# A gated cross-attention and mixture-of-experts block on one core: another opening, other step tables for chunks 0 and 1, and an end in two halves

## The chip, the cores and the metric

The kernel runs on one core of a Trainium2 chip. The metric is device time in microseconds (us). The engines that matter are TensorE (PE, with its weight loads shown as PEld), VectorE (DVE), ScalarE (ACT), GpSimd (POOL), and SyncE (SP), which here only issues transfers. Each engine works through its own instruction list in order, and semaphores order the engines among each other.

## The reference, cut to what matters

```python
# x: (32, 128, 128); layer_idx: (128,), one matrix number of 32 for each position
def _L0_xattn_ref(x, layer_idx, weight):
    w = weight[layer_idx]
    return jnp.einsum('bsd,sod->bso', x, w)
def _L0_ffn_ref(x, router_W, router_b, sW1, sb1, sW2, sb2, eW1, eb1, eW2, eb2):   # E = 15, K = 3
    shared = jax.nn.relu(xt @ sW1 + sb1) @ sW2 + sb2
    probs = jax.nn.softmax(xt @ router_W + router_b, axis=-1)
    top_p, top_i = jax.lax.top_k(probs, K)
    cw = zeros.at[rows, top_i].set(top_p)
    h = jax.nn.relu(jnp.einsum('nd,edh->neh', xt, eW1) + eb1)
    ye = jnp.einsum('neh,ehd->ned', h, eW2) + eb2
    return shared + jnp.einsum('ned,ne->nd', ye, cw)
x = x + jnp.tanh(g_xattn[0]) * _L0_xattn_ref(_layernorm(x), itok, ctx)
x = x + jnp.tanh(g_ffn[0]) * _L0_ffn_ref(_layernorm(x), ...)
```

All 15 experts and the shared one are computed for every token; the router's weight of an expert that is not chosen is zero.

## The kernel before, in words

**Tiling.** The 4096 tokens are worked in 8 chunks of 512. A chunk covers 16 positions of all 32 sequences, as 4 tiles of 128 tokens. Each chunk passes through three stages. Stage A is the first layer norm (`stats1`, `means1`, `rsqrt1`, `shift1`, `norm1`), a transpose (`transpose_xn`, `copy_xnT`), and `cross`: one 128x128 matrix per position, picked by index, multiplies that position's 32 tokens, and `add_cross` adds the result to x. Stage B is the second layer norm, a transpose, a split of the normalized input in a high and a low part (`hi_x2`, `lo_x2`), the router (`router`, `shift_logits`, `exps`, `probabilities`, `top_three`, `gates`) and the transposed gates (`transpose_gates`, `copy_gates`). Stage C is the experts, 16 steps u of one expert each (u = 0 is the shared one).

**One step of stage C.** PE multiplies into one of four z banks (`first`, three products of 512 columns: high by high, high by low, low by high). DVE takes max with the bias and multiplies by the gate (`scale`, writes `t_all`); the shared expert has no gate. ACT makes the high part `t_hi`, and POOL or DVE the low part `t_lo`. Five steps later (`LAG`) PE adds the second layer's three products into `y_bank` (`second`). `finish_y` adds a term for the biases of the second layer (`off_rows`), then ACT copies y, PE transposes it, DVE adds it to x (`add_y`) and SP stores it. `first` of step u waits for `scale` of step u - 4, since there are four z banks.

**Order.** Every engine's list is written out by hand. Stages A and B of later chunks are put between the steps of the current one by tables (`A_USUAL`, `B_USUAL`, and for chunk 0 `A_FIRST`, `B_FIRST`). In chunk 0 the first-norm statistics of chunks 3 to 7 are taken too (`LATE_STATS`). Chunks 1 to 4 run in a loop of two chunks a turn, 5 to 7 are written out.

**Opening.** All loads are issued by SP, the 32 matrices (2 MB, `ctx_raw`) in four transfers. PE transposes them four at a time into z banks, ACT and DVE copy them out to `ctxT` (L779, L1067). The first chunk's `cross_first` reads its matrices straight from `ctxT` at an address in a register, against a zero-padded input. The matrices of the second chunk and all later ones are copied to `ctx_of_pos` by one transfer per position, issued by SP (`gather`, L273). The weights are split in a high part (ACT, L785) and a low part (DVE L1099, POOL L403). The bias term is computed (`offsets`, L616 to L628) before chunk 0's steps. The gates are written to a scratch tensor in DRAM and read back spread over all partitions (`write_gates`, `spread_gates`); for the first six experts of chunk 0 PE spreads them instead (`spread_directly`) and ACT copies them (`copy_spread`, L739).

## Time and profile before

| what | us |
|---|---|
| median of the 3 runs | 266.29 (265.63 to 267.07) |
| span of the profiled execution | 264.0 |
| what lies between that span and the median | 2.29 |
| PE busy | 237.7 (90%) |
| DVE busy | 198.2 (75%) |
| POOL busy | 150.5 (57%) |
| ACT busy | 135.6 (51%) |

The profile shows one execution; its time is counted from its first instruction to its last. Of PE the busy time says little by itself, because products overlap: what counts is where it stands still, and at which granted clock it runs. The whole program falls into three parts: an opening up to the first expert product at about 39.6 us, chunk 0's steps up to 71.6, and seven chunks with a short end behind them.

### The profile page before, as it was taken

How to read it: one execution, taken by the hardware profiler on the slowest of the kernel's cores; microseconds unless marked ns; L12 is line 12 of the kernel's file. 1: busy time of each engine (PE TensorE's matmuls, PEld its weight loads, DVE VectorE, ACT ScalarE, POOL GpSimd, SP SyncE). 2: the span in 40 equal slices, each digit the busy share in tenths (PEclk: the TensorE clock that was granted, in tenths of full speed). 3: DMA queues.
4: the chain of work that ended last, by engine and by line, in shares of the span. 5: the costliest groups of instructions: out<-in, count | busy, mean ns of one | idle time of the engine just before them, and what ended most of it. 6: DMA issues, size and time to landing. Idle time of an engine off the chain costs nothing.

```text
span 264.0 us, 5117 instructions
## 1 busy us (share of the span) xinstructions
PE 237.7 (90%) x1297; PEld 191.5 (73%) x1297; DVE 198.2 (75%) x556; ACT 135.6 (51%) x259; POOL 150.5 (57%) x128
## 2 busy tenths in 40 slices
PE   0886559897999999999999999999999989999992
PEld 0786547665877888788878887888888868887881
DVE  4356885999996988698859976997698868766641
ACT  1454407834565377537752775277537544444430
POOL 5106332656765468546853685369547855675760
PEclk9998555997999999999999999999999999999999
DMA  6999923930993069706960696059406911770101
GB/s 169 240 273 227 212 81 95 322 108 13 344 312 94 12 188 351 258 12 192 363 235 9 175 369 245 8 171 367 176 15 206 357 66 44 260 338 2 41 1 40
DMA packets 32423, 46.14 MB, mean 175 GB/s; under 512 B 3833, under 2 KB 26394, under 8 KB 29458
## 3 DMA queue, kind: packets, MB, share of 16 engines
q1 hardware_dynamic: 32016, 45.77, 55.2%
q10 hardware_dynamic: 386, 0.13, 0.3%
q8 instruction: 8, 0.13, 0.2%
q14 instruction: 13, 0.11, 0.1%
HBM read 36.21 MB, written 2.34 MB: 146 GB/s over the span
## 4 chain that ended last, share of the span: by engine, by line
PE 59%; DVE 14%; POOL 7%; issue 7%; SPq 5%; ACT 4%; DMA 2%; ACTq 0%; DVEq 0%; POOLq 0%
PE y_bank L441 9%; PE z L441 9%; PE y_bank L442 9%; PE y_bank L443 8%; PE z L443 8%; PE z L442 8%; POOL t_lo L426 6%; DVE t_all L989 2%; PE att_bank L470 2%; ACT xn L686 2%; SPq L317 2%; DVE bn L842 2%; DMA x_sb<-in_x 2%; DVE shift L858 1%; PE flip_bank L495 1%
## 5 line engine op out<-in xcount | busy, mean ns | idle before, releaser
L426 POOL TENSOR_TENSOR t_lo<-t_all,t_hi 128x512 fp32r<-128x512 f32 x96 | 125.6, 1316 | 76.4 <-ACT t_hi L755 67.4
L755 ACT ACTIVATE t_hi<-t_all 128x512 fp32r<-128x512 f32 x128 | 79.4, 628 | 91.7 <-DVE t_all L989 81.9
L989 DVE SCALAR_TENSOR_TENSOR t_all<-z,neg_b1T,gates_all 128x512 f32<-128x512 f32 x120 | 87.6, 745 | 26.1 <-PE z L443 22.5
L441 PE MATMUL z<-x_hi,w_hi 128*128 128x512 f32 x128 | 54.9, 429 | 0.0
L441 PE MATMUL y_bank<-t_hi,w_hi 128*128 128x512 f32 x128 | 51.8, 404 | 1.3 <-ACT y_sb L731 1.3
L443 PE MATMUL z<-x_hi,w_lo 128*128 128x512 f32 x128 | 51.5, 402 | 0.0
L442 PE MATMUL y_bank<-t_lo,w_hi 128*128 128x512 f32 x128 | 51.1, 399 | 0.0
L442 PE MATMUL z<-x_lo,w_hi 128*128 128x512 f32 x128 | 51.0, 399 | 0.0
L443 PE MATMUL y_bank<-t_hi,w_lo 128*128 128x512 f32 x128 | 50.8, 397 | 0.0
L998 DVE TENSOR_TENSOR t_lo<-t_all,t_hi 128x512 fp32r<-128x512 f32 x32 | 25.7, 802 | 7.1 <-ACT t_hi L755 6.9
L390 POOL TENSOR_TENSOR rstd<-var_eps,minus_half 128x4 f32<-128x4 f32 x16 | 17.1, 1066 | 24.4 <-DVE var_eps L853 14.5
L441 PEld LDWEIGHTS y_bank<-t_hi,w_hi 128*128 128x128 f32 x128 | 24.1, 188 | 8.7 <-ACT y_sb L731 2.1
L686 ACT ACTIVATE xn<-x_sb,shift,rstd 128x128 f32<-128x128 f32 (+1 forms) x64 | 27.4, 483 | 4.7 <-DVE shift L858 4.7
L443 PEld LDWEIGHTS z<-x_hi,w_lo 128*128 128x128 f32 x128 | 24.6, 192 | 6.1
L441 PEld LDWEIGHTS z<-x_hi,w_hi 128*128 128x128 f32 x128 | 24.7, 193 | 5.6 <-issue 1.0
L443 PEld LDWEIGHTS y_bank<-t_hi,w_lo 128*128 128x128 f32 x128 | 24.3, 190 | 5.9
L442 PEld LDWEIGHTS y_bank<-t_lo,w_hi 128*128 128x128 f32 x128 | 24.4, 190 | 5.5
L442 PEld LDWEIGHTS z<-x_lo,w_hi 128*128 128x128 f32 x128 | 24.8, 194 | 4.2
L591 PE MATMUL z<-ident,gates_all 128*128 128x128 f32 x32 | 7.0, 398 | 7.7 <-DMA gates_all<-in_ctx 7.7
L591 PEld LDWEIGHTS z<-ident,gates_all 128*128 128x128 f32 x32 | 6.0, 212 | 8.3 <-issue 6.6
L961 DVE SCALAR_TENSOR_TENSOR out_sb<-small_bank,scales,x_sb 128x512 f32<-128x512 f32 x8 | 5.9, 741 | 5.1 <-PE small_bank L582 5.0
L511 PE MATMUL small_bank<-router_parts,x_hi 128*128 128x32 f32 x32 | 7.6, 263 | 2.3 <-ACT x_hi L708 1.5
(102 smaller groups left out, 243.1 us busy)
## 6 DMA issues: line engine op xcount, KB each, us to landing
gates_all<-gates_scratch SPq DMA_DIRECT2D x15, 1024.0 KB, 7.3
gates_all<-gates_scratch SPq DMA_DIRECT2D x8, 1280.0 KB, 7.4
ctx_of_pos<-ctxT SPq DMA_DIRECT2D x112, 64.0 KB, 4.9
gates_all<-gates_scratch SPq DMA_DIRECT2D x7, 512.0 KB, 4.3
gates_all<-in_ctx SPq DMA_DIRECT2D x4, 512.0 KB, 8.1
out_dram<-out_sb SPq DMA_DIRECT2D x32, 64.0 KB, 1.7
x_sb<-in_x SPq DMA_DIRECT2D x4, 384.0 KB, 9.2
gates_all<-in_L_ffn_eW SPq DMA_DIRECT2D x1, 960.0 KB, 6.4
```

The costliest lines, as they stand in the source:

```text
L390: pool.tensor_tensor(rstd, veps, minus_half[:, 0:veps.shape[-1]], ALU.pow).then_inc(rsd, 1)
L426: pool.tensor_tensor(t_lo[n][:, :], t[n], t_hi[n][:, :].bitcast(F32), ALU.subtract).then_inc(t_lo_made_pool, 1)
L441: nc.tensor.matmul(ps_out, wh, xh, start=start, stop=False)
L442: nc.tensor.matmul(ps_out, wh, xl, start=False, stop=False)
L443: return nc.tensor.matmul(ps_out, wl, xh, start=False, stop=stop)
L511: nc.tensor.matmul(small_bank[:, i * 2 * NE:(i + 1) * 2 * NE], x2_hi[p][:, sl], router_parts[:, :, :].rearrange("p h e -> p (h e)"), start ...
L591: mm = nc.tensor.transpose(z[m % Z_BANKS][:, i * P:(i + 1) * P], ctx_raw[:, m * TILES + i, :], ident[:, :])
L686: last = nc.scalar.activation(dst[:, i, :], x_sb[:, at, :].rearrange("p a d -> p (a d)"), ACT.Identity, bias=nmr[:, own], scale=rstd[:, own])
L755: nc.scalar.activation(t_hi[n][:, :], t[n], ACT.Copy).then_inc(t_hi_made, 1)
L961: nc.vector.scalar_tensor_tensor(out_sb[p][:, :, :].rearrange("p i d -> p (i d)"), small_bank[:, :], scales[:, 1:2], x_of(c), ALU.mult, AL ...
L989: nc.vector.scalar_tensor_tensor(t[n], z[u % Z_BANKS][:, :], neg_b1T[:, u:u + 1], gates_all[:, u - 1, :], ALU.max, ALU.mult).then_inc(t_re ...
L998: nc.vector.tensor_tensor(t_lo[n][:, :], t[n], t_hi[n][:, :].bitcast(F32), ALU.subtract).then_inc(t_lo_made_dve, 1)
```

## The change

The loop is gone, all 8 chunks are written out. From chunk 2 on the tables are the same as before. What differs:

- **Loads.** A partition now takes 8 whole rows of the matrices (4 KB in one piece) instead of one row of each matrix; the copies out of the z banks undo the permutation with a stride. x of chunk 0 is issued by ACT, of chunk 1 by SP between the third and the fourth matrix transfer. The two tanh inputs are loaded behind the matrices, and ACT's list begins with the tanh. w1 and w2 come in halves.
- **Picks by register.** For chunk 0 DVE copies 8 of the 16 matrices from `ctxT` to `ctx_of_pos` and ACT the other 8, for chunk 1 ACT copies all 16, each 128x128 with the source address in a register. SP's `gather` starts with chunk 2.
- **Fillers.** `keep_awake` is 30 transposes of the identity ahead of the matrices, 14 behind the first cross, and 2 more.
- **First chunk in halves.** Cross, add, second norm, transpose and split of chunk 0 run for two tiles at a time. The first norm of chunks 0 and 1 and the second of chunk 0 are on DVE.
- **z ahead of gates.** The products of steps 0 to 4 and the cross of chunk 1 stand before `transpose_gates(0)`.
- **Weights.** The low parts are split in small pieces over POOL and DVE and partly put inside chunk 0's steps. The bias term is computed at steps 11 to 15 of chunk 0, and its product is first in the sum of y instead of last (second in line for chunk 0).
- **Tables.** Chunk 0 and 1 have their own. First-norm statistics are taken three chunks ahead (chunk 2 in chunk 0, 3 and 4 in chunk 1, then one each).
- **Shared t** (max with the bias for u = 0) is an ACT instruction with Relu. DVE makes 3 of 16 low parts instead of 4, POOL 13 instead of 12. The addition of epsilon moves from DVE to POOL.
- **Gates** are spread in five groups; only four experts go through PE in chunk 0.
- **End.** The last y is copied, transposed, added and stored in two halves, the second stored by ACT.

```diff
-    LATE_STATS = {3: 2, 4: 4, 5: 6, 6: 9, 7: 11}
+    LATE = dict(stats1=9, means1=10, rsqrt1=11, shift1=15)
+    Y_COPY = LAG - 2
-    GROUP = [range(0, 2), range(2, 6), range(6, 10), range(10, E)]
+    GROUP = [range(0, 2), range(2, 4), range(4, 8), range(8, 11), range(11, E)]
-    DVE_LO = [1, 5, 9, 13]
+    def dve_lo(c):
+        return [0, 1, 5] if c == 0 else [11, 13, 15] if c == LAST else [2, 10, 13]
...
+                rows = ctx_w.rearrange("m o d -> (m o) d")[n * ROWS * P:(n + 1) * ROWS * P, :]
+                sp.dma_start(ctx_raw[:, n, :, :].rearrange("p j d -> p (j d)"),
+                             rows.rearrange("(p j) d -> p (j d)", j=ROWS)).then_inc(ctx_loaded[n], 16)
+                if n == CTX_LOADS - 2:
+                    load_x(sp, 1)
+            sp.dma_start(scales_in[:, 0:1], g_xattn.partition_broadcast(P)).then_inc(scales_loaded, 16)
...
+            gather(2, range(0, 10))
+            write_gates(0)
+            spread_gates(0, range(DIRECT, DIRECT + 1))
+            sp.wait_ge(w1_lo_dve, len(W1_LO_DVE))
+            sp.wait_ge(w1_lo_pool, len(W1_LO_POOL))
+            spread_gates(0, range(DIRECT + 1, len(GROUP)))
+            gather(2, range(10, POS))
+            for c in range(4, NCHUNK):
+                load_x(sp, c)
...
+            pe.wait_ge(ident_made, 2)
+            keep_awake(30, y_bank)
...
+            cross_first(0)
+            cross_first(1)
+            keep_awake(14, z[3])
+            transpose_first(0)
...
+            transpose_first(1)
+            first_two()
+            first(0, 2)
+            first(0, 3)
+            cross(1)
+            first(0, 4)
+            transpose_gates(0)
...
+                    if c == 0 and u == NE - 1:
+                        transpose_offsets()
...
+            act.wait_ge(scales_loaded, 32)
+            nc.scalar.activation(scales[:, :], scales_in[:, :], ACT.Tanh).then_inc(scales_ready, 1)
...
+            def pick(c, n):
+                return nc.scalar.activation(ctx_of_pos[c][:, n, :],
+                                            ctxT[:, bass.ds(at[c * POS + n - 2 * TILES], 1), :].rearrange("p a o -> p (a o)"),
+                                            ACT.Copy)
...
+                nc.scalar.activation(t[0], z[0][:, :], ACT.Relu, bias=biasT[:, 0, E:NE]).then_inc(t0_ready, 1)
...
+                    if c == 0 and u == 15:
+                        split_offsets()
```

The first place is ACT's list from the last copy of the matrices to the exponentials of chunk 0. Before, the copies (L779) are followed by the zero-padded input, the tanh, the weights' high parts, the norms and the split.

```order
L779 ACTIVATE ctxT<-z 128x512 x2
L800 ACTIVATE t_all<-flip_bank 128x4x32 x4
L803 ACTIVATE scales<-scales_in 128x2
L785 ACTIVATE w_hi<-gates_all 128x1024 x2
L686 ACTIVATE xn<-x_sb,shift,rstd 128x128 x4
L785 ACTIVATE w_hi<-w_raw 128x1024
L700 ACTIVATE xnT<-flip_bank 128x512
L686 ACTIVATE xn<-x_sb,shift,rstd 128x128 x4
L708 ACTIVATE x_hi<-flip_bank 128x512
L785 ACTIVATE w_hi<-w_raw 128x1024
L712 ACTIVATE exps_sb<-logits 128x60
```

Now the same stretch holds 24 picks (L855): 8 before the first high part, 6 behind `copy_xnT` (L745), and 10 between the second half of the split (L751) and the exponentials (L762).

```order
L834 ACTIVATE ctxT<-z 128x128x4 x2
L855 ISA
L855 ACTIVATE ctx_of_pos<-ctxT 128x128
...
L839 ACTIVATE w_hi<-gates_all 128x512
L745 ACTIVATE xnT<-y_bank 128x512
...
L751 ACTIVATE x_hi<-flip_bank 128x256
L839 ACTIVATE w_hi<-gates_all 128x512
L751 ACTIVATE x_hi<-y_bank 128x256
...
L762 ACTIVATE exps_sb<-logits 128x60
```

The norms of this stretch have left ACT, the other weights' high parts stand behind the exponentials, and the picks stand in their place. (`gates_all` is the buffer that holds the raw w1 and the raw matrices until the gates need it.)

The second place is PE's list at the end of chunk 0's steps, and where the transpose of the bias term stood before (L628, in the opening, between the router and the cross of chunk 1).

```order
L511 MATMUL small_bank<-router_parts,x_hi 128x32
L513 MATMUL small_bank<-router_parts,x_lo 128x16
L628 MATMUL z<-ident,off_blocks 80x128
L470 MATMUL att_bank<-ctx_of_pos,xnT 32x128 x16
L525 MATMUL flip_bank<-ident,gates_tok 112x128 x4
L441 MATMUL z<-x_hi,w_hi 128x512
```

```order
L582 MATMUL y_bank<-t_hi,w_hi 128x512
L583 MATMUL y_bank<-t_hi,w_lo 128x512
L584 MATMUL y_bank<-t_lo,w_hi 128x512
L638 MATMUL small_bank<-ident,off_blocks 80x128
L555 MATMUL z<-x_hi,w_hi 128x512
L556 MATMUL z<-x_lo,w_hi 128x512
```

The transpose (L638) now stands between the last product of step 15 of chunk 0 and the first product of chunk 1 (L555).

The third place is DVE's list around steps 3 to 5 of chunk 0: before, with a late chunk's statistics (L842, L849, L853) at nearly every step.

```order
L989 SCALAR_TENSOR_TENSOR t_all<-z,neg_b1T,gates_all 128x512
L849 BN_AGGR mean_var<-bn 128x2 x4
L853 TENSOR_SCALAR var_eps<-mean_var 128x4
L989 SCALAR_TENSOR_TENSOR t_all<-z,neg_b1T,gates_all 128x512
L842 BN_STATS bn<-x_sb 128x6 x4
L901 TENSOR_TENSOR logits<-small_bank,router_bias 128x60
```

```order
L1114 SCALAR_TENSOR_TENSOR t_all<-z,neg_b1T,gates_all 128x512
L1135 TENSOR_TENSOR w_lo<-w_raw,w_hi 128x512
L930 BN_STATS bn<-x_sb 128x6 x4
L1114 SCALAR_TENSOR_TENSOR t_all<-z,neg_b1T,gates_all 128x512
L1020 SCALAR_TENSOR_TENSOR shift<-mean_var,rstd 128x4
L937 BN_AGGR mean_var<-bn 128x2 x4
```

The statistics shown in the second piece are the only ones of a first norm in chunk 0's steps (chunk 2's), the addition of epsilon has left DVE, and pieces of the weights' low parts (L1135) have come in.

## Rows read from the trace of the kernel before

**Rows 1.** Stretches: length, busy time of PE, PEld, DVE, ACT, POOL; clock; DMA share, GB/s.

```profile
6.60:13.20 6.60, 5.49 (x24) 4.87 (x25) 2.12 (x9) 3.00 (x7) 1.03 (x1) 1.00 0.97 240
...
60.00:67.00 7.00, 5.79 (x21) 4.70 (x22) 6.76 (x27) 2.97 (x5) 4.10 (x5) 0.76 0.20 52
67.00:71.60 4.60, 4.60 (x22) 3.70 (x20) 4.57 (x14) 2.50 (x6) 3.34 (x4) 1.00 1.02 347
71.60:99.10 27.50, 27.18 (x155) 21.49 (x154) 23.23 (x61) 15.83 (x32) 16.80 (x14) 1.00 0.51 161
99.10:125.60 26.50, 26.50 (x155) 21.37 (x154) 21.60 (x57) 15.58 (x32) 17.00 (x15) 1.00 0.62 205
...
258.10:264.00 5.90, 0.88 (x5) 0.42 (x4) 0.75 (x1) 0.60 (x1) 0.00 (x0) 0.98 0.18 44
```

**Rows 2.** Waits of PE from 100 us on: total, times, longest.

```profile
PE y_bank L441 <- ACT y_sb L731: 1.3, 2, 0.9
```

**Rows 3.** Opening in order of time: start, length, engine, line, instruction, count, idle before.

```profile
15.38 4.16 SPq L252 DMA_DIRECT2D x_sb<-in_x  x4
...
15.40 0.69 DVE L1067 COPY ctxT<-z 128x512 f32<-128x512 f32 x1 [1.24 <-PE z L591]
...
15.46 0.78 ACT L800 ACTIVATE t_all<-flip_bank 128x128 f32<-128x128 f32 x4
...
20.96 19.02 SPq L273 DMA_DIRECT2D ctx_of_pos<-ctxT  x26
...
24.34 1.01 POOL L390 TENSOR_TENSOR rstd<-var_eps,minus_half 128x4 f32<-128x4 f32 x1 [2.59 <-DVE var_eps L1009]
...
35.53 0.25 ACT L712 ACTIVATE exps_sb<-logits 128x60 f32<-128x60 f32 x1 [3.36 <-DVE logits L910]
...
38.84 1.10 PE L525 MATMUL flip_bank<-ident,gates_tok 128*112 128x128 f32 x4 [2.78 <-DVE gates_tok L951]
...
42.13 0.60 ACT L739 ACTIVATE gates_all<-y_bank 128x512 f32<-128x512 f32 x1 [0.95 <-PE y_bank L568]
```

**Rows 4.** ACT's 512-column instructions by shape: busy, mean ns, idle before.

```profile
L755 ACT ACTIVATE t_hi<-t_all 128x512 fp32r<-128x512 f32 x128 | 79.4, 628 | 91.7 <-DVE t_all L989 81.9 <-DVE shift L858 7.6 <-DVE t_all L978 1.7
...
L708 ACT ACTIVATE x_hi<-flip_bank 128x512 fp32r<-128x512 f32 x8 | 4.7, 584 | 1.3 <-PE flip_bank L495 1.3
```

**Rows 5.** DVE in order of time, opening and chunk 0.

```profile
38.23 0.29 DVE L948 CAST gates_tok<-gates_tok 128x60 fp32r<-128x60 f32 x2
...
58.74 1.41 DVE L948 CAST gates_tok<-gates_tok 128x60 fp32r<-128x60 f32 x2
...
68.15 0.86 DVE L842 BATCH_NORM_STATS2 bn<-x_sb 128x6 f32<-128x128 f32 x4
...
69.64 0.37 DVE L849 BATCH_NORM_AGGREGATE mean_var<-bn 128x2 f32<-128x6 f32 x4
...
70.05 1.08 DVE L853 TENSOR_SCALAR var_eps<-mean_var 128x4 f32<-128x4 f32 x1
...
71.70 0.71 DVE L858 SCALAR_TENSOR_TENSOR shift<-mean_var,rstd 128x4 f32<-128x4 f32 x1
...
73.00 0.67 DVE L998 TENSOR_TENSOR t_lo<-t_all,t_hi 128x512 fp32r<-128x512 f32 x1
...
73.60 0.74 DVE L989 SCALAR_TENSOR_TENSOR t_all<-z,neg_b1T,gates_all 128x512 f32<-128x512 f32 x1
```

**Rows 6.** PE in order of time: a product at the low clock, the first of chunk 1.

```profile
62.79 0.63 PE L442 MATMUL y_bank<-t_lo,w_hi 128*128 128x512 f32 x1
...
71.60 0.40 PE L441 MATMUL z<-x_hi,w_hi 128*128 128x512 f32 x1
```

**Rows 7.** The end in order of time.

```profile
258.36 0.60 ACT L731 ACTIVATE y_sb<-y_bank 128x512 f32<-128x512 f32 x1 [3.00 <-PE y_bank L574]
...
259.70 0.75 DVE L961 SCALAR_TENSOR_TENSOR out_sb<-small_bank,scales,x_sb 128x512 f32<-128x512 f32 x1 [5.01 <-PE small_bank L582]
...
260.48 1.72 SPq L310 DMA_DIRECT2D out_dram<-out_sb  x4
```

More of the change, by code:

```diff
@@ new lines, in _ @@
+            for n in range(len(W2_LO_POOL)):
+                lo_w2(n)
+            for n in range(4, len(W1_LO_POOL)):
+                lo_w1(n)
+            for c in range(NCHUNK):
+                for u in range(NE):
+                    for f, at_step in plan(c):
+                        if at_step.get("rsqrt1") == u:
+                            rsqrt1(f)
+                        if at_step.get("rsqrt2") == u:
+                            rsqrt2(f)
+                    if not on_dve(c, u):
+                        low(c, u)
@@ L658, in experts @@
[L658 to L666 removed]
+                        if at_step.get("transpose3") == u:
+                            transpose_gates(f)
@@ new lines, in _ @@
+            copy_ctx(0)
+            copy_ctx(2)
+            copy_xnT(0)
+            copy_ctx(4)
+            copy_ctx(6)
+            act.wait_ge(ctx_copied_act, CTX_BANKS // 2)
+            act.wait_ge(ctx_copied_dve, CTX_BANKS // 2)
+            for i in range(TILES):
+                for q in (2, 3):
+                    last = pick(0, TILES * q + i)
+                last.then_inc(picked_act, 1)
+            hi_w1(0, 4)
+            copy_xnT(1)
+            for n in range(0, 6):
+                pick(1, n)
@@ new lines, in _ @@
+            hi_first(0)
+            hi_w1(4, 8)
+            hi_first(1)
+            for n in range(6, POS):
+                last = pick(1, n)
+            last.then_inc(picked_second, 1)
+            exps(0)
+            shared_t(0)
+            hi_t(0, 0)
+            hi_w2(0, 8)
+            copy_gates(0)
+            copy_spread(1)
+            hi_w1(8, 16)
+            for c in range(NCHUNK):
+                for u in range(NE):
+                    if c > 0 and u == 0:
+                        shared_t(c)
+                    if c > 0 or u > 0:
+                        hi_t(c, u)
+                    if c == 0 and u in (1, 2):
+                        copy_spread(u + 1)
+                    if c == 0 and u == 1:
+                        hi_w2(8, 16)
+                    for f, at in plan(c):
@@ L828, in _ @@
-            with act.Fori(0, LOOPS) as k:
-                for r in (1, 2):
-                    experts((k, r), plan((k, r)))
-            for n, c in enumerate(TAIL):
-                experts(c, plan(c, len(TAIL) - n))
-            copy_y(c)
+                    if u == Y_COPY and c > 0:
+                        copy_y(c - 1)
+            act.wait_ge(y_added, (LAST + 1) * NE)
+            act.wait_ge(y_transposed, LAST)
+            for half in range(2):
+                own = slice(half * HALF, half * HALF + HALF)
+                nc.scalar.activation(y_sb[:, own], y_bank[:, own], ACT.Copy).then_inc(y_copied, 1)
@@ new lines, in _ @@
+            if on_dve(LAST, NE - 1):
+                low(LAST, NE - 1)
+            for half in range(2):
+                dve.wait_ge(y_transposed, LAST + half + 1)
+                if half == 0:
+                    dve.wait_ge(out_stored[LAST % 2], 16 * Q * (LAST // 2))
+                own = slice(half * HALF, half * HALF + HALF)
+                bank = [small_bank, flip_bank][half]
+                nc.vector.scalar_tensor_tensor(out_sb[LAST % 2][:, 2 * half:2 * half + 2, :].rearrange("p i d -> p (i d)"),
+                                               bank[:, own], scales[:, 1:2], tiles_of(LAST, 2 * half, 2), ALU.mult,
+                                               ALU.add).then_inc(out_ready, 1)
```

1310 lines of the change are left out of this document (684 added, 626 removed).

## The prediction, written before the result was known

> **What bounds the kernel now.** I read the stretches first, to see where PE is full. From 99.10 us PE is busy for all of a chunk's 26.50 us at the full granted clock, and for 27.18 of 27.50 in chunk 1 [rows 1]. DVE, ACT and POOL are at 21.6, 15.6 and 17.0 there. So from chunk 2 on only PE's own work counts, and the change leaves that alone: 96 products of 512 columns and the same transposes, router and cross. Then I read PE's waits behind 100 us: 1.3 us in two waits for the copy of y, and no more ahead of the end [rows 2]. The time to be had lies ahead of 71.60, where chunk 1's first product starts [rows 6], and behind 258.10.
>
> In the opening the reader is to see a chain in which PE hardly matters: the last matrix is copied at 15.40 + 0.69 = 16.1; the exponentials of chunk 0 end at 35.8; PE transposes its gates from 38.84; the first gate that went through PE is copied at 42.13 + 0.60 = 42.7 [rows 3]. In chunk 0 the chain of waits runs through DVE, whose last scaling of that chunk ends at 73.60 + 0.74 = 74.3 [rows 5]. Between 60 and 67 DVE is busy for 6.76 of 7.00 us and PE for 5.79, at a mean clock of 0.76 [rows 1].
>
> **The change part by part,** on the clock of the profiled execution (span 264.0; the median is 2.29 higher, and I add that at the end).
>
> *All matrices copied: 16.1 before, 16.0 now.* What lies ahead of the last matrix is 32 matrices and 8 pieces of x of 64 KB each, 2.6 MB. While loading, the chip moved 240 GB/s with the DMA engines 0.97 busy, and 347 GB/s when it spread gates in longer pieces [rows 1]. With a start near 2 us this gives 9.5 to 12.9; I take 11.0, since the pieces are now longer. The tanh inputs come behind it (11.3), and ACT's first compute instruction waits for them. A load of indices into registers is bounded by nothing and by SP's own gap of 1.4 us (from 15.38 + 4.16 to 20.96) [rows 3]; I take 1.4. Then five 512-column copies at 0.58 to 0.63 [rows 4]: 16.0. The fillers lie beside the loads. So the faster load is eaten by ACT's order, and this step gains nothing.
>
> *From there to the exponentials: 19.7 us before, 10.2 now.* Gone are the second layer norm's trip over ACT, half of every instruction's width, and DVE's and POOL's long weight pieces in between. A pick is not in the trace. From below: ACT copies four 128-column blocks out of PSUM in 0.78 us, 0.20 each; from above: SP's register-addressed transfers, 26 in 19.02 us, 0.73 each [rows 3]. I take 0.30, near the ACT row, with something for the SBUF source (0.63 against 0.58 at 512 columns [rows 4]) and for the register step. Eight picks bring 18.4, the second half of the cross 19.1, add and statistics of two tiles 20.2, POOL's addition (0.2, not shown, between nothing and one power) and its power at 1.01 [rows 3] 21.4, normalizing on DVE 21.9, transpose 22.3. ACT, with a weight piece, `copy_xnT`, six picks and the half splits, is ready at 22.9; low half 23.3, router 24.6, logits 25.8. The last ten picks end at 25.9, so two chains meet; the exponentials end at 26.2.
>
> *From the exponentials to the first gate: 6.9 before, 5.6 now.* Probabilities, top three and gates keep their 3.0 us (35.78 to 38.84). Transposes 0.8 (1.10 at the low clock), the parts 0.6, spread 0.4, copy 0.6, semaphores 0.2 follow. Before, the unneeded copy and the first z product stood in between. So 31.8 against 42.7: 10.9 us gained.
>
> *Chunk 0 on DVE: 31.6 before, 25.1 now.* A late chunk's statistics cost 0.86 + 0.37 + 1.08 + 0.71 = 3.0 in the rows [rows 5], 2.7 without overlap; undisturbed turns are shorter, I take 2.2. Five go (11.0), chunk 2's comes in for 1.3. Two low parts fewer at 0.6 each. Added: three weight pieces of 512 columns at 0.65 (the low part's 0.67), 0.8 for splitting the bias term, 1.1 for chunk 1's second statistics. That is 31.6 - 9.7 - 1.2 + 3.8 = 24.5, and 0.6 for waiting on ACT's late w1 piece. DVE ends at 56.9.
>
> *PE behind it.* Before, PE entered chunk 1 at 71.60, 2.7 us ahead of DVE's end. Now it may not: the transpose of the bias term stands at the end of its chunk 0 and waits for DVE's split, which stands behind the last scaling. Queued behind it are all of chunk 1's products, and DVE, ACT and POOL wait for those. So PE starts chunk 1 at 57.1 and, with 26.5 us of work, chunk 2 at 83.6, against 99.10: 15.5 gained. From this I take off 1.0 for the clock: a product at the low clock lasts 0.63 instead of 0.40 [rows 6], and 0.23 on the first four or five products is 1.0. I take off another 1.0 for SP: between chunk 0's and chunk 1's gates it must issue 14 gathers at 0.73 and 16 pieces of x, and the gates of chunk 1 come behind them in its list.
>
> *Later chunks.* POOL's 13th low part, ACT's shared t and the later statistics lie beside PE's 26.5; POOL would stand at about 19 to 20 us of 26.5, and if it were the bound it would cost what it exceeds. The y wait of 1.3 [rows 2] goes, since ACT now copies y one step sooner and the bias product, no longer in front of the copy, comes after. Its cover is the product of step 5 (three products, 0.7 us) over a copy of 0.6; without it, 0.1 to 0.6 a chunk.
>
> *The end.* Copy 0.60, add 0.75 [rows 7] and the transposes between them are done in halves; the second half is ready about 0.5 earlier, and as many transfers follow on two queues.
>
> Sum: 15.5 - 1.0 - 1.0 + 1.3 + 0.5 = 15.3; 264.0 - 15.3 = 248.7, and with 2.29 **251.0 us**.
>
> **A rule against it.** DVE's cast of the gates takes 0.29 us in the opening and 1.41 in chunk 0, where POOL is at work [rows 5]. The change gives POOL more to do beside DVE in chunk 0: two weight pieces behind the gates, two more later, and 13 low parts. The Trainium skill, "SBUF — State Buffer", section "Who interferes with whom", says that the port pair both share is locked for a whole instruction, and that a DVE instruction with two SBUF inputs contends too. By that rule about eight more DVE instructions of chunk 0 could each be held. The trace's cast agrees.
>
> **The rivals.**
> - *DVE held by POOL in chunk 0.* For it: the cast, 1.12 longer. Against: the addition of epsilon, held as well (1.08), leaves DVE. Eight instructions at half that price cost 4.4 us: 255.
> - *SP late with chunk 1's gates.* SP's pieces of x took 4.16 / 4 = 1.04 each in the crowded opening [rows 3]. At that price instead of about 0.45, 16 of them cost 9 us more, of which PE's first five steps of chunk 1, 7 us that need no new gate, cover some 4: 5 us, 256. Against: the DMA engines are not crowded then.
> - *The clock stays low.* For it: it fell after DVE's hold near 60 us [rows 1]. If the opening's products and the first 14 of chunk 1 run low, 0.23 x 14 = 3.2: 254.
> - *A faster opening.* Matrices at 9.5, registers for nothing, and neither wait nor low clock behind: 2.9 + 2.0 less, 246.
> - *Picks at SP's price.* 0.43 more on 24 picks, all in ACT's list ahead of the exponentials: 10.3, so 261.
> - *Slower than before.* The same mechanism, alone: the picks on ACT. It decides from 0.30 + (15.3 + 1.3) / 24 = 0.99 us a pick; at 1.05 the time is 269. Against it stand ACT's own row and PE, which reads its 16 matrices by register without a visible price.
> - *That the change does not do what it says* would be the fillers alone, and is the clock's rival.
>
> **How the numbers follow.** My forecast (249 to 253.5) 0.36; faster opening 0.17; SP 0.15; clock 0.13; POOL 0.12; picks at SP's price 0.05; slower 0.02. The range 245.5 to 258.5 holds the first five but for the ends of each and leaves out the picks. About 0.5% (1.3 us) is what a measurement of this kernel can tell from no change. All cases but the last and a late tail of the picks are faster by more: 0.96; the rest 0.02 and 0.02.
>
> **What would show it.** Right: picks of about 0.3 us from start to start; the exponentials' end near 26, the first gate near 32; no statistics but one in chunk 0's DVE; PE waiting at the bias term's transpose; chunks of 26.5 us, and 0 us for the copy of y. Wrong: the last matrix copied well before or after 16, gate transfers as what DVE waits for in chunk 1, or a chunk from 2 on longer than 26.5.

## The result, and the profile after

The changed kernel takes 264.54 us in the median of 20 executions (262.21 to 267.21), the kernel before 266.03 (265.34 to 267.19): a ratio of 0.9916 with an interval of 0.9895 to 0.9938. It is 0.8% faster, where 251.0 was forecast and 245.5 to 258.5 given as the range. The time is 13.5 us above the forecast. The ratios leave out executions more than 1.5% above the fastest of their kernel (two of these 20, two of the four of e2 below), which the medians include. The profiled execution has a span of 261.2 us and took 263.0, 1.5 under the median.

The page of the profile after shows little of that by itself: the share of PE rises only to 91%, and its clock row has low places between 7 and 26 us, near 40 us and near 70 us (a digit of the row below is a slice of 6.5 us, in tenths of the full clock).

```profile
PE 236.8 (91%) x1339; PEld 191.0 (73%) x1339; DVE 187.3 (72%) x546; ACT 140.4 (54%) x277; POOL 164.3 (63%) x159
...
PEclk9857997999899999999999999999999999999999
```

To see where the gain went I read the milestones of the forecast from the timeline of this execution and set them beside the sum:

| step | forecast | measured | difference |
|---|---|---|---|
| all matrices copied | 16.0 | 19.25 | +3.25 |
| from there to the exponentials' end | 10.2 | 10.1 | -0.1 |
| from there to the first gate copied | 5.6 | 5.6 | 0 |
| from there to DVE's end of chunk 0, the bias split with it | 25.1 | 33.4 | +8.3 |
| from there to PE's first product of chunk 1 | 0.2 | 0.2 | 0 |
| chunk 1 | 28.5 | 30.1 | +1.6 |
| from chunk 2's first product to the end of the span | 163.1 | 162.6 | -0.5 |
| span | 248.7 | 261.2 | +12.5 |

Two terms hold nearly all of it: the matrices and, above all, chunk 0. The forecast took 99.10, a boundary of [rows 1], for the start of chunk 2 before the change; its first product stood at 98.94 there, and now it stands at 98.60. So nearly all that the new opening gave was used up by then, and 2.5 of the 2.8 us between the two spans come from behind that point.

**The opening.** The rows are from the timeline of the changed kernel (start and length in us, engine, line, operation; in brackets the idle time ahead of it and what ended it). They answer to [rows 3].

```profile
9.03 0.87 DVE L930 BATCH_NORM_STATS2 bn<-x_sb 128x6 f32<-128x128 f32 x4 [6.06 <-DMA x_sb<-in_x]
...
11.25 0.20 ACT L848 ACTIVATE scales<-scales_in 128x2 f32<-128x2 f32 x1 [6.70 <-DMA scales_in<-in_g_ffn]
...
12.98 1.09 ACT L834 ACTIVATE ctxT<-z 128x512 f32<-128x512 f32 x2 [1.52 <-issue]
...
13.14 1.11 PE L448 MATMUL flip_bank<-ident,xn 128*128 128x128 f32 x4 [4.80 <-DVE xn L950]
...
18.56 0.69 DVE L959 COPY ctxT<-z 128x512 f32<-128x512 f32 x1 [1.87 <-PE z L434]
...
19.44 1.71 ACT L855 ACTIVATE ctx_of_pos<-ctxT 128x128 f32 x8 [1.14 <-DVE ctxT L959]
...
21.65 3.08 PE L645 MATMUL z<-ident 128*128 128x128 f32 x14
...
29.08 0.25 ACT L762 ACTIVATE exps_sb<-logits 128x60 f32<-128x60 f32 x1 [0.63 <-DVE logits L1048]
...
34.33 0.60 ACT L805 ACTIVATE gates_all<-flip_bank 128x512 f32<-128x512 f32 x1 [0.65 <-PE flip_bank L594]
```

The reader is to see two engines that wait for each other through their own lists. ACT's first copy starts at 12.98, as forecast: the scales, then 1.52 us for the registers. But PE waited too, 4.80 us for a tile of x whose statistics stand on DVE behind the landing at 9.03. After that its transposes ran at half clock (1.11 for four), and each of the last four copies waited for them. Picks cost 1.71 / 8 = 0.21 us, less than the 0.30 taken.

**Chunk 0.** PE's and DVE's waits between the first gate and chunk 1 (us in total, times, longest):

```profile
PE small_bank L517 <- issue: 2.6, 1, 2.6
PE z L555 <- DVE t_all L1114: 2.4, 2, 2.0
PE small_bank L638 <- DVE off_blocks L1147: 1.9, 1, 1.9
PE flip_bank L496 <- ACT xn L734: 1.3, 1, 1.3
...
DVE t_all L1114 <- PE z L557: 4.2, 3, 1.8
DVE w_lo L1129 <- ACT w_hi L839: 1.4, 1, 1.4
DVE t_lo L1123 <- ACT t_hi L826: 1.2, 1, 1.2
```

And the windows of that stretch (length, busy time of PE, weight loads, DVE, ACT, POOL, then granted clock, DMA share, GB/s):

```profile
34.26:68.70 34.44, 26.02 (x154) 20.07 (x154) 25.29 (x77) 18.81 (x35) 21.98 (x22) 0.95 0.50 156
...
55.00:62.00 7.00, 7.00 (x73) 5.95 (x72) 4.45 (x21) 1.94 (x4) 4.61 (x4) 1.00 0.29 82
```

DVE is busy for 25.29 us, so of the 33.6 us from the first gate to chunk 1 it stood idle for 8.3. Before the change, in the stretch of 31.6 us that the forecast started from, it was busy for 28.75 and idle for 2.85:

```profile
42.70:74.30 31.60, 28.39 (x148) 22.02 (x147) 28.75 (x105) 18.25 (x38) 19.23 (x17) 0.90 0.59 196
```

No engine of the changed kernel is full over the whole stretch; from 55 to 62 PE is. The two waits that no engine's length explains are read from the timeline, the router's and the one at the end:

```profile
46.27 1.32 POOL L362 TENSOR_TENSOR rstd<-var_eps,minus_half 128x4 f32<-128x4 f32 x1
...
47.57 1.26 POOL L398 TENSOR_TENSOR t_lo<-t_all,t_hi 128x512 fp32r<-128x512 f32 x1
47.62 1.22 DVE L942 SCALAR_TENSOR_TENSOR shift<-mean_var,rstd 128x4 f32<-128x4 f32 x1 [0.33 <-POOL rstd L362]
...
49.43 0.68 DVE L1027 TENSOR_TENSOR x_lo<-flip_bank,x_hi 128x512 fp32r<-128x512 f32 x1
...
50.20 0.25 PE L517 MATMUL small_bank<-router_parts,x_hi 128*128 128x32 f32 x1 [2.64 <-issue]
...
52.03 0.98 DVE L1048 TENSOR_TENSOR logits<-logits,logit_max 128x60 f32<-128x60 f32 x1
...
65.54 2.50 POOL L398 TENSOR_TENSOR t_lo<-t_all,t_hi 128x512 fp32r<-128x512 f32 x2 [3.78 <-ACT t_hi L826]
...
66.81 1.27 DVE L1144 CAST off_blocks<-off_whole_T 128x16 fp32r<-128x16 f32 x1
...
68.42 0.31 PE L638 MATMUL small_bank<-ident,off_blocks 128*80 128x128 f32 x1 [1.93 <-DVE off_blocks L1147]
```

The shift of four numbers takes 1.22 us and ends with POOL's low part beside it (47.57 + 1.26 = 48.83); the cast takes 1.27 (to 68.08) and ends with a later pair of them (68.04). The other shift of four numbers in this chunk, at 43.05, takes 0.15. Behind the shift stands the low part of chunk 1's activations, and PE's router needs that: "issue" means only that the trace names no releaser.

**Chunk 1** has the same pair once more, now on the path of y:

```profile
77.58 1.26 DVE L942 SCALAR_TENSOR_TENSOR shift<-mean_var,rstd 128x4 f32<-128x4 f32 x1
...
78.88 0.88 ACT L722 ACTIVATE xn<-x_sb,shift,rstd 128x128 f32<-128x128 f32 x2 [1.42 <-DVE shift L942]
79.66 0.57 ACT L798 ACTIVATE y_sb<-y_bank 128x512 f32<-128x512 f32 x1
...
80.28 0.49 PE L605 MATMUL y_bank<-gatesT_parts,off_rows 80*128 80x512 f32 x1 [1.64 <-ACT y_sb L798]
```

**The end** answers to [rows 7]. The last product starts at 255.38, the second half is added at 257.13, and the span ends at 261.2: 5.4 us behind the last product's end, 5.7 before.

```profile
255.38 0.40 PE L584 MATMUL y_bank<-t_lo,w_hi 128*128 128x512 f32 x1
255.81 0.66 ACT L918 ACTIVATE y_sb<-y_bank 128x256 f32<-128x256 f32 x2 [2.77 <-PE y_bank L584]
...
257.13 0.47 DVE L1263 SCALAR_TENSOR_TENSOR out_sb<-flip_bank,scales,x_sb 128x256 f32<-128x256 f32 x1
```

### The profile page after: what moved, and what is told of

It reads as the page before. It is cut to its first block, busy times and chain, and to the rows that moved or that the text cites. A ratio compares the mean times of both kernels' runs of the same rounds, so it can differ in the third digit from the quotient of the medians.

```text
span 261.2 us, 4773 instructions
## 1 busy us (share of the span) xinstructions
PE 236.8 (91%) x1339; PEld 191.0 (73%) x1339; DVE 187.3 (72%) x546; ACT 140.4 (54%) x277; POOL 164.3 (63%) x159
## 4 chain that ended last, share of the span: by engine, by line
PE 78%; DVE 9%; ACT 5%; issue 3%; DMA 2%; ACTq 1%; DVEq 0%
PE y_bank L584 10%; PE y_bank L582 10%; PE z L555 10%; PE y_bank L583 10%; PE z L557 10%; PE z L556 10%; DMA x_sb<-in_x 2%; PE att_bank L477 2%; DVE t_all L1114 2%; PE flip_bank L448 2%; PE flip_bank L496 1%; PE z L434 1%; PE small_bank L519 1%; PE small_bank L517 1%; DVE bn L930 1%
## 5 line engine op out<-in xcount | busy, mean ns | idle before, releaser
L398 POOL TENSOR_TENSOR t_lo<-t_all,t_hi 128x512 fp32r<-128x512 f32 x104 | 135.8, 1314 | 57.9 <-ACT t_hi L826 57.1
L1114 DVE SCALAR_TENSOR_TENSOR t_all<-z,neg_b1T,gates_all 128x512 f32<-128x512 f32 x120 | 88.1, 742 | 34.6 <-PE z L557 31.4
L555 PE MATMUL z<-x_hi,w_hi 128*128 128x512 f32 x126 | 53.7, 426 | 2.4 <-DVE t_all L1114 2.4
L557 PE MATMUL z<-x_hi,w_lo 128*128 128x512 f32 x126 | 50.1, 397 | 0.0
L556 PE MATMUL z<-x_lo,w_hi 128*128 128x512 f32 x126 | 49.6, 394 | 0.0
L555 PEld LDWEIGHTS z<-x_hi,w_hi 128*128 128x128 f32 x126 | 24.2, 192 | 8.4 <-POOL w_lo L384 2.4
L557 PEld LDWEIGHTS z<-x_hi,w_lo 128*128 128x128 f32 x126 | 23.9, 190 | 5.5
L1123 DVE TENSOR_TENSOR t_lo<-t_all,t_hi 128x512 fp32r<-128x512 f32 x24 | 19.3, 804 | 3.8 <-ACT t_hi L826 3.7
L734 ACT ACTIVATE xn<-x_sb,shift,rstd 128x128 f32<-128x128 f32 x28 | 12.2, 482 | 6.1 <-DVE shift L1020 6.1
L722 ACT ACTIVATE xn<-x_sb,shift,rstd 128x128 f32<-128x128 f32 x24 | 10.4, 484 | 3.4 <-DVE shift L942 3.4
L930 DVE BATCH_NORM_STATS2 bn<-x_sb 128x6 f32<-128x128 f32 x32 | 6.9, 278 | 6.1 <-DMA x_sb<-in_x 6.1
L1020 DVE SCALAR_TENSOR_TENSOR shift<-mean_var,rstd 128x4 f32<-128x4 f32 x7 | 6.5, 931 | 3.9 <-POOL rstd L379 3.9
L448 PE MATMUL flip_bank<-ident,xn 128*128 128x128 f32 x28 | 4.9, 303 | 4.8 <-DVE xn L950 4.8
```

The source lines that it names most:

```text
L398: pool.tensor_tensor(t_lo[n][:, :], t[n], t_hi[n][:, :].bitcast(F32), ALU.subtract).then_inc(t_lo_made_pool, 1)
L555: nc.tensor.matmul(zu, w1_hi[:, u, :], x2_hi[p][:, :], start=True, stop=False)
L556: nc.tensor.matmul(zu, w1_hi[:, u, :], x2_lo[p][:, :], start=False, stop=False)
L557: nc.tensor.matmul(zu, w1_lo[:, u, :], x2_hi[p][:, :], start=False, stop=True).then_inc(z_done, 1)
L722: last = nc.scalar.activation(xn[:, i, :], x_sb[:, m, :], ACT.Identity, bias=shift1[:, m:m + 1], scale=rstd1[:, m:m + 1])
L734: last = nc.scalar.activation(xn2[:, i, :], x_sb[:, c * TILES + i, :], ACT.Identity, bias=shift2[:, i:i + 1], scale=rstd2[:, i:i + 1])
```

## The experiments

My theory after this reading (A in the expectations): the stalls just shown are terms of their own. The rivals: PE's low clock takes back what a shorter chain gives (B), or the engines wait for each other in turn, so that a stall removed comes back as another. The letters in the text below are those of each run's own expectation. All kernels start from the changed one. Medians are of three to nine executions (the changed kernel's of 20); the ratio is to the kernel before on the same chip, which stood between 265.8 and 266.9 in these sessions, so that differences of medians of about 1 us say little. The two milestones, the end of the first gate's copy and chunk 1's first product, are those of the one profiled execution.

| run | edit | median us | ratio, interval | first gate | chunk 1 starts |
|---|---|---|---|---|---|
| changed | | 264.54 | 0.9916 [0.9895, 0.9938] | 34.9 | 68.5 |
| e1 | opening's order | 261.82 | 0.9817 [0.9751, 0.9882] | 31.7 | 68.8 |
| e2 | bias term early | 265.39 | 0.9874 [0.9778, 0.9971] | 34.6 | 67.1 |
| e3 | shift of chunk 2 later | 262.80 | 0.9872 [0.9811, 0.9932] | 34.4 | 68.0 |
| e4 | opening held awake | 263.59 | 0.9899 [0.9859, 0.9938] | 35.0 | 68.7 |
| e5 | e1, e2, e3 and e11 | 254.39 | 0.9549 [0.9510, 0.9589] | 31.2 | 59.2 |
| e6 | e5, held awake | 254.85 | 0.9592 [0.9528, 0.9657] | 32.6 | 60.5 |
| e7 | chunk 0 held awake | 263.54 | 0.9885 [0.9840, 0.9930] | 34.8 | 70.1 |
| e8 | without the 14 fillers | 267.42 | 1.0034 [1.0006, 1.0062] | 39.2 | 74.4 |
| e9 | e5 without e1 | 259.64 | 0.9786 [0.9753, 0.9818] | 34.9 | 64.6 |
| e10 | e5 without e2 | 258.59 | 0.9740 [0.9718, 0.9762] | 31.4 | 65.0 |
| e11 | y ahead of the normalizing | 263.42 | 0.9898 [0.9856, 0.9940] | 35.6 | 72.7 |
| e12 | e5, w1's low part later | 254.25 | 0.9552 [0.9518, 0.9586] | 31.4 | 61.2 |
| e13 | e1, held awake | 262.59 | 0.9851 [0.9794, 0.9907] | 32.5 | 69.3 |
| e14 | e2, held awake | 260.97 | 0.9803 [0.9741, 0.9865] | 35.5 | 65.6 |

### e1: the order of the opening

```
 ACT:  registers, copy_ctx(0), (2), (4), (6), tanh, copy_xnT(0)
       # was: tanh, registers, copy_ctx(0), (2), copy_xnT(0), copy_ctx(4), (6)
 DVE:  copy_ctx(1), (3), stats1(0), means1(0), copy_ctx(5), stats1(1), means1(1), copy_ctx(7)
       # was: both statistics first
 PE:   all transpose_ctx, then transpose_xn(0), transpose_xn(1)
```

> Only the order of the opening is changed: ACT loads its indices and copies all four of its matrix banks ahead of the tanh, DVE copies two of its banks ahead of the statistics of x and the others between them, PE transposes all the matrices ahead of the first normalized tile. Theory A (the copies of the matrices were late because ACT waited for the scales, PE for x, and then ran at the low clock, and not because of the loads): last matrix copied near 13.5 instead of 19.3, exponentials' end near 24.5 instead of 29.3, and the gain carried to the end, 264.5 - 4.5 = 260. Rival B (the loads set it): last matrix copied not before 16, time 262 to 263. Rival C (gained in the opening, given back in chunk 0, where later weight pieces, ACT or the clock wait instead): last matrix near 13.5, but chunk 1 starts no earlier than 67 and the time is 263 to 264.5.

```profile
10.40 1.09 PE L434 MATMUL z<-ident,gates_all 128*128 128x128 f32 x8 [0.31 <-DMA gates_all<-in_ctx]
...
12.82 0.66 DVE L957 COPY ctxT<-z 128x512 f32<-128x512 f32 x1
```

The last matrix was copied at 13.5, the value expected, and the first gate at 31.7. So the loads were not the reason for 19.25; the lists of ACT, DVE and PE were. The exponentials ended at 26.1, not 24.5: the chain over the statistics and the normalizing of x on DVE is the later one now (PE waits 3.07 us for the first normalized tile). Only 2.7 us of time came, and chunk 1 starts where it did. The windows of e1 show a low clock in between (a stretch from the first gate on):

```profile
36.00:48.00 12.00, 9.76 (x28) 6.30 (x28) 9.96 (x27) 7.74 (x17) 8.70 (x9) 0.55 0.87 293
48.00:57.00 9.00, 9.00 (x36) 7.38 (x36) 5.49 (x24) 2.93 (x6) 3.94 (x4) 0.65 0.36 100
```

### e2: the bias term early

```
-if c == 0 and 11 <= u <= 13: offsets(range(5 * (u - 11), 5 * (u - 10)))
+if c == 0 and 5 <= u <= 7: offsets(range(5 * (u - 5), 5 * (u - 4)))
 split_offsets at u == 15 -> 9, transpose_offsets at u == 15 -> 12
 the first product waits for the copy of the gates, no longer for the logits alone
```

> Only the bias term is moved within chunk 0: its 15 small products from steps 11 to 13 to steps 5 to 7, where PE waits, DVE's split from step 15 to 9, its transpose from step 15 to 12. Theory A (the second half of chunk 0 is bound by PE, 3.5 us of it for these products, and PE waits 1.9 at the end for the split): chunk 1 starts near 63.5 instead of 68.5, its first products no longer at the low clock (1.7), time 258 to 259.5. Rival B (PE and DVE wait for each other in turn; what goes there comes back as another wait): chunk 1 starts after 66.5 and the time is 263 to 264.5. Rival C (the products cost in steps 5 to 7 what they cost later): only the hold of 1.9 goes, 262.5.

The hold of 1.9 is gone, chunk 1 starts 1.4 earlier, and the median is no better. But the four executions run from 261.26 to 266.08, and the ratio's interval from 0.978 to 0.997 leaves room for anything from no gain over the changed kernel to some 4 us. The profile, of an execution of 265.61, has a low clock from 39 to 57 (0.53, then 0.71), and chunk 1's start is where B had it. Alone this run doesn't tell what the bias term costs; e10 does.

### e3: the shift one step later

```
-A_2 = dict(..., rsqrt1=5, shift1=6, norm1=6, transpose1=10, ...)
+A_2 = dict(..., rsqrt1=5, shift1=7, norm1=7, transpose1=10, ...)
```

> Only one step is moved: in chunk 0 the shift and the normalizing of chunk 2's tiles go from step 6 to step 7, so that DVE's low part of chunk 1's activations stands ahead of that shift and no longer behind it. Theory A (the router's 2.6 us of waiting on PE is the shift, which waited for POOL's power and then took 1.22 beside POOL's low part): the wait falls below 0.8, chunk 1 starts near 66.5 and the time is 262.5. Rival B (the wait is off the chain or comes back at the next scaling): wait gone, chunk 1 near 68, time 264 to 264.5. Rival C (an instruction fetch on PE, since the trace names no releaser): the 2.6 us stay.

```profile
47.36 0.67 DVE L1027 TENSOR_TENSOR x_lo<-flip_bank,x_hi 128x512 fp32r<-128x512 f32 x1
...
47.95 0.38 DVE L942 SCALAR_TENSOR_TENSOR shift<-mean_var,rstd 128x4 f32<-128x4 f32 x1
...
48.13 0.25 PE L517 MATMUL small_bank<-router_parts,x_hi 128*128 128x32 f32 x1 [1.10 <-issue]
```

With the low part ahead of the shift the router's wait is 1.1 instead of 2.6 (A had less than 0.8). A fetch of instructions on PE would not have gone with DVE's order. The median is 1.7 less, A's within 0.3, but the intervals overlap, and chunk 1 starts at 68.0, where B had it, and not at 66.5: from the first gate to there the profile has 33.6 us, as before. So what the wait came from is shown, and what it is worth alone is not. e10, which has this edit beside e1's and e11's, stands near where the three medians add up (264.5 - 2.7 - 1.7 - 1.1 = 259.0, measured 258.6).

### e4, e7, e8: small transposes without use

```
 e4: PE, behind the fourth bank of matrices     + keep_awake(24, y_bank)
 e7: PE in chunk 0, ahead of the first gate, step 6's product, chunk 1's transposes, its router
                                                + keep_awake(4), (10), (6), (10) into att_bank
 e8: PE, behind chunk 0's cross                 - keep_awake(14, z[3])
```

> 24 small transposes without use are added on PE between the fourth bank of matrices and the first normalized tile, where PE waited 4.8 us. Theory A (that wait let the clock fall, 0.60 from 12 to 20 us, and the low clock lies on the chain): the granted clock from 12 to 20 stays above 0.9, the transposes of four tiles take 0.66 instead of 1.11, first gate copied near 32.5 instead of 34.9, time 262. Rival B (the chain of the opening runs through ACT's and DVE's copies): clock higher, first gate after 34.3, time 264 to 264.5. Rival C (24 are too few or end too early): the clock falls all the same, no difference.

The clock from 12 to 20 rose only to 0.79 (0.60 in the changed kernel), and the first gate came at 35.0. That is nearest to B, but it does not decide: in this profile ACT's first copy starts 1.0 later (13.96), the last matrix is copied only 0.14 later (19.39), and from 15.90 on PE's transposes ran at half clock again (1.06 for four, against 0.66 at 14.00).

> The changed kernel with nothing but small transposes without use in chunk 0: 4 ahead of the first gate, 10 ahead of step 6's product, 6 ahead of chunk 1's transposes, 10 ahead of its router, all in places where PE waited 0.8, 2.0, 1.3 and 2.6 us. Theory B: the low clock near 39 us goes (0.50 there, 0.94 behind), the one at 69 stays, since the wait of 1.9 ahead of it is not filled; mean clock 0.970 to 0.975, time 262.5 to 263.5 in the median. Rival C: clock higher, time the same, 264.5, since DVE, ACT and POOL set chunk 0. Rival D: clock unchanged.

The low spell at 39 went, others came at 27 and 51, and the one near 70 stayed; 1.0 us less, at the edge of what can be told.

> The changed kernel without the 14 fillers between chunk 0's cross and the transposes of its second layer norm. Theory A (they end 0.5 us after what they stand in front of is ready, and lie at the low clock, so they cost a little and hold nothing): the first transposes 0.4 earlier, time 264 to 264.5. Theory B (without them PE waits 3 us more and the clock stays low for the gates and into chunk 0): clock from 24 to 39 at 0.5 to 0.7, time 265.5 to 267.

Here it is shown that these 14 fillers hold the clock and that this is worth time: without them the clock from 24 to 36 us is 0.52 instead of 0.95, the time is 2.9 us more, and slower than before the change. The stretch from 24 to 36 us, of e8:

```profile
24.00:36.00 12.00, 10.92 (x61) 8.22 (x62) 5.51 (x32) 5.99 (x19) 3.81 (x6) 0.52 0.20 57
```

and of the changed kernel:

```profile
24.00:36.00 12.00, 10.34 (x77) 7.17 (x76) 7.66 (x35) 7.89 (x21) 4.85 (x7) 0.95 0.19 55
```

### e11: y ahead of the normalizing

```
-A_3 = dict(..., shift1=3, norm1=3, transpose1=6, copy1=5, ...)
+A_3 = dict(..., shift1=4, norm1=4, transpose1=6, copy1=6, ...)
```

> The changed kernel with one edit in chunk 1: shift and normalizing of chunk 3 go from step 3 to step 4, so that ACT copies y ahead of the normalizing, which waits for a shift of 1.26 that POOL holds. Theory A: PE's wait of 1.6 for the copy of y falls below 0.5, time 264.5 - 1.3 = 263.2. Rival B (PE waits for the normalized tile instead, two steps later): 264 to 264.5.

The wait for y is no longer among PE's waits, and the median is 1.1 less; the intervals overlap almost wholly. Its profile shows more than it was meant to. Up to chunk 1 this is the changed kernel, instruction for instruction, and yet chunk 1 starts at 72.7 instead of 68.5. The changed kernel:

```profile
36.00:48.00 12.00, 8.07 (x27) 5.39 (x27) 9.32 (x28) 8.38 (x16) 8.89 (x10) 0.86 0.78 283
48.00:57.00 9.00, 6.80 (x44) 5.74 (x45) 8.21 (x28) 4.90 (x11) 5.92 (x5) 1.00 0.48 123
57.00:69.00 12.00, 10.07 (x84) 8.37 (x84) 7.00 (x22) 3.91 (x7) 6.05 (x7) 1.00 0.30 77
```

and e11:

```profile
36.00:48.00 12.00, 8.39 (x25) 5.19 (x25) 9.38 (x28) 9.26 (x17) 8.20 (x9) 0.72 0.78 269
48.00:57.00 9.00, 7.99 (x23) 6.14 (x22) 5.49 (x13) 3.57 (x8) 5.31 (x5) 0.50 0.49 128
57.00:69.00 12.00, 12.00 (x97) 10.16 (x96) 7.93 (x25) 3.43 (x6) 3.82 (x4) 0.94 0.15 44
```

Full clock missing, summed over the rows as (1 - clock) x length: 1.7 us in the first, 8.6 in the second. Chunk 0, from the first gate to chunk 1, took 33.6 and 37.1. So 6.9 us more of missing clock went with 3.5 us more of time, about 0.5 for each. The 18 executions of the changed kernel that the ratio uses say the same: fitted to (1 - mean clock) x span, their time grows by 0.52 us for each missing us. No run sets the clock alone, so this is a comparison of executions, and it does not hold for every kernel: over the four executions of e5 the fit gives 0.21, over those of e4 and of e10 nothing. In e1 8.6 us are missing from 36 to 57 (12 x 0.45 + 9 x 0.35); at 0.5 for each of the 6.9 more, that is 3.5, and 3.3 had been won at the first gate: an estimate that would explain where e1's gain went, and no proof.

### e5, e9, e10, e12: together, and with one part taken out

e5 has the edits of e1, e2, e3 and e11. e9 leaves out e1's, e10 leaves out e2's. e12 moves DVE's `lo_w1(0)` from `u == 1` to `u == 2`.

> Three edits together: the opening's order of the first experiment, the bias term early of the second, the shift of chunk 2 one step later of the third, and beside these, in chunk 1, the shift and normalizing of chunk 3 one step later, so that ACT copies y ahead of them. Theory A (each stall is a term of its own, the terms add): 264.5 - 2.7 - 2 - 1.7 - 1.3 = 257. Theory B (shown in part by the first four runs: PE's low clock comes after its waits and takes back what a shorter chain gives; every microsecond lost to the clock costs 0.55): the gain depends on the clock, about 258.4 - 2.5 - 2 - 1.5 - 1.5 = 251 with no low clock at all, and 257 to 260 with 11 to 14 us lost to it. Rival C: no better than the opening's order alone, 261.8.

10.2 us less than the changed kernel, 4.5% less than before: more than the 5.5 that the parts gave alone by their medians (2.7, nothing, 1.7 and 1.1). By the ratios it is 9.8 against 5.4. DVE's waits in chunk 0 of e5:

```profile
DVE w_lo L1127 <- ACT w_hi L837: 1.4, 1, 1.4
DVE t_lo L1121 <- ACT t_hi L824: 1.2, 1, 1.2
...
DVE t_all L1112 <- PE z L557: 0.5, 1, 0.5
```

and the window of that stretch:

```profile
31.30:60.00 28.70, 25.75 (x154) 20.33 (x154) 24.48 (x77) 18.35 (x34) 19.77 (x20) 0.94 0.51 173
```

The stretch from the first gate to chunk 1 is 28.0 us, from 31.2 to 59.2, instead of 33.6; what DVE waited for PE (4.2) is 0.5. The cast of the bias term, at 48.87 where POOL is not in a low part, takes 0.17 instead of 1.27:

```profile
48.87 0.17 DVE L1142 CAST off_blocks<-off_whole_T 128x16 fp32r<-128x16 f32 x1
```

> The kernel of run e5 with the changed kernel's own opening: bias term early, chunk 2's shift one step later, y copied ahead of chunk 3's normalizing. Theory A (the terms of chunk 0 and 1 carry the larger part, and are worth together what the opening's order leaves of 10.1): 254.4 + 2.7 = 257.1. Theory B (the opening's order is worth more beside them than alone, since alone it was lost to the clock): 254.4 + 3.3 (first gate 34.9 against 31.2 to 31.7) + clock = 258 to 260. Rival C (chunk 0's edits alone are as weak as e2 and e3 were alone): 261 or more.

> The kernel of run e5 with the bias term where the changed kernel has it (steps 11 to 13, split and transpose at 15). Theory A (PE bounds the second half of chunk 0, so the 3.5 us of these products and the hold of 1.9 come back whole): chunk 1 starts 5 us later, the clock falls behind the hold, time 254.4 + 5 to 7 = 259.5 to 261. Rival B (alone that edit gave nothing that could be measured, 265.4 against 264.5): 255 to 257.

> The kernel of run e5 with DVE's low part of w1 behind chunk 0's second scaling instead of ahead of it. Theory A (DVE stood idle for 1.36 us there, waiting for ACT's high part, with the scaling behind it that frees a bank for PE): the wait of PE for that scaling (0.87) goes, time 253.5 to 254. Rival B (the gate transfers, which wait for the low parts because they land on the raw weights, come later and DVE waits for them): 254.5 to 256. Rival C: within 0.3 of 254.4.

So the opening's order is worth 5.2 us beside the others (2.7 alone), and the bias term 4.2 (alone not to be told from nothing). e9 is B; e10 lies between A and B. e12 is C: the 1.4 us that DVE waits there lie beside other waits.

### e6, e13, e14: with the clock held

```
 e6, e13: + keep_awake(14, y_bank) ahead of transpose_xn(0)
 in chunk 0, at the four places of e7: e6 (4), (10), (6), (5); e13 (4), (10), (4), (4); e14 (4), (6), (6), (6)
```

> The kernel of the run before it with small transposes without use added where PE waits: 14 ahead of the first normalized tile, and in chunk 0 4 ahead of the first gate, 10 ahead of step 6's product, 6 ahead of chunk 1's transposes, 5 ahead of its router. Theory B (waits of PE bring the low clock, and the low clock costs): mean granted clock above 0.97, no stretch of more than 4 us at the low clock behind 27 us, 2 to 4 us faster than without them, 254 to 256. Rival C (the small transposes cost PE as much as the clock gives back): same time within 1 us. Rival D (they don't hold the clock): clock as before, time as before or 1 us more.

The mean clocks are 0.979 to 0.993 (0.968 to 0.986 in e5), the time is no better: C. The first gate comes 1.3 later in its profile, but not through the fillers ahead of it: e14 has the same four there, and from the exponentials to the first gate it takes 5.6 us, as the changed kernel does. In e6 the low clock fell on the products from 25 to 27 us, which lasted 0.63 instead of 0.40.

> The opening's order of e1 with small transposes without use where PE waits: 14 ahead of the first normalized tile, and in chunk 0 4 ahead of the first gate, 10 ahead of step 6's product, 4 ahead of chunk 1's transposes, 4 ahead of its router. Theory B (e1's gain of 3.3 us at the first gate was lost to the clock in chunk 0, 0.5 from 36 to 54 us): the clock stays at 1.0 from 36 to 54, chunk 1 starts near 65.5 instead of 68.7, time 258.5 to 260. Rival C (the chain of DVE, ACT and POOL sets chunk 0, so the clock's spell cost nothing): clock higher, chunk 1 after 68, time 261.5 to 262.5.

> The early bias term of e2 with small transposes without use where PE waits in chunk 0: 4 ahead of the first gate, 6 ahead of step 6's product, 6 ahead of chunk 1's transposes, 6 ahead of its router. Theory B (e2's edit is worth 4, as between e10 and e5, but alone its gain went to the clock, 0.5 from 39 to 48 and lower on to 57): clock from 39 to 57 above 0.9, time 260 to 261.5. Rival C (alone the edit only moves the waits): clock higher, time 264 to 265.5.

e14 has B's time: clock at 1.00 from 39 to 48 and 0.81 on to 57, and a median 4.4 us below e2's. But single executions overlap (e2 261.26 to 266.08, e14 260.63 to 262.42), and by the ratios the difference is 1.9 us, with intervals that overlap. That the held clock brings out the gain of the early bias term is likely by this, and not shown. e13 does not settle its question. From 36 to 48 the clock was at 1.00, but then it fell, where PE was busy all the time:

```profile
36.00:48.00 12.00, 6.87 (x33) 4.88 (x34) 10.46 (x28) 7.61 (x16) 8.53 (x10) 1.00 0.87 303
48.00:57.00 9.00, 9.00 (x38) 7.60 (x38) 5.41 (x25) 3.33 (x8) 4.24 (x4) 0.62 0.42 115
```

The waits for the router (2.2) and the split (2.0) were still there, and the time was near C's. For e1, then, the price of the clock rests on the executions compared under e11, not on a held clock. That stalls removed came back as others, the second rival, is as open there.

## Why the prediction was wrong, step by step

- *All matrices copied, 16.0: 3.25 too early.* I had ACT wait for the scales and then make five copies one behind the other. The five copies have PE's transposes between them, PE waited 4.80 for x, and then ran at half clock. e1 shows 13.5 with the same loads, and PE's last wait for one of them ends at 10.40 there, so the landing at 11.0 was near enough; the term that failed is the chain from it. A last copy well after 16 was named as a sign of being wrong, and it came.
- *The picks, 0.30: 0.21.* The two rivals that rested on dear picks fall with it.
- *Exponentials, first gate, PE's hold behind DVE: right to 0.1 each.* For the first there is some luck in it: the eight picks ended 0.5 earlier than summed, and what stands behind them took 0.4 longer (8.2 instead of 7.8). The hold at the bias term's transpose stands in the trace as forecast. What I didn't price is that the same term puts 3 x 1.17 = 3.5 us on PE just where PE is full.
- *Chunk 0 on DVE, 25.1: this is the step that failed, by 8.3.* The sum took the length of the stretch, 31.6, for DVE's work, changed it by -9.7, -1.2 and +3.8, and added 0.6 of waiting. DVE had been busy for only 28.75 of it, so the same balance makes 21.7 us of work. That the measured work of 25.3 meets the 25.1 of the sum is chance.

  Two things were missed. The work is 3.6 more than the balance: three instructions that ended with one of POOL's took 1.22, 0.98 and 1.27 us, where the same ones take 0.15 (at 43.05), 0.22 (at 28.83) and 0.17 (in e5): 2.9 together. And the waiting is 8.1 (33.4 - 25.3) where the sum held 3.4 (2.8 as before, and 0.6), 4.7 more: PE had been nearly as full as DVE before (28.39 of the 31.60), and once work had gone from DVE, neither its list nor any other alone set the length. I took none of the others up in this term.

  The runs say where the waiting comes from, but do not price its parts one by one. From the first gate to chunk 1 the profiles have 33.6 us with the later shift alone (e3), 32.5 with the early bias term alone (e2), 29.7 with both (e9), and 28.0 with the opening's order as well (e5); without the early bias term the last is 33.6 again (e10), and 4.2 us of time go with it. So 5.6 of the 8.3 come back with these edits together, and not without the bias term's among them. Each length is of one execution, and their clocks differ (0.83 in e9, 0.85 in e10, 0.94 in e5). The 2.7 that are left I can't put down to a part.
- *POOL's hold on DVE was a rival at 0.12, with eight instructions at half the price, 4.4 us.* It acts, but on few and small ones: five between 47 and 79 us took 1.22, 0.98, 1.27, 1.24 and 1.26, three of them in chunk 0. What the rival missed is that it matters by what stands behind as well: the router, the end of chunk 0, the copy of y. The rule cited from the Trainium skill, "SBUF — State Buffer", section "Who interferes with whom", that the pair is held for a whole instruction, agrees with the ends in the rows (48.84 beside 48.83, 68.08 beside 68.04).
- *The clock was a rival at 0.13, 254, by 14 products at 0.23.* The mechanism is there, the size was not told: e8 shows 2.9 us for the fillers alone, and the time of the changed kernel's executions, which differ by up to 5 us, goes with their clock (0.52 for each missing us).
- *Chunk 1, 28.5: 30.1.* In place of the 1.0 for the clock, 1.7 us of clock are missing (0.77 from 68.7 to 76), the 1.0 for SP did not come, and the wait for y that was to go stayed here with 1.64, behind a held shift (e11).
- *From chunk 2 on: 0.5 better than forecast.* The y wait of 1.3 is gone, as forecast, and the end gives 0.3, not 0.5. Chunk 2 takes 26.9 us, longer than 26.5, which was named as a sign of being wrong; 0.3 of it is a wait of PE for normalized tiles. The three chunks behind it take 26.2 each.
